# A scan matmul's repeated moving columns: one copy instead of two in the last matmul of each output half

### What does this kernel compute?

```python
def _derivative(q, p, drive, coupling, bias):
    i_couple = jnp.tanh(q) @ coupling.T
    dq = q - q ** 3 / 3.0 - p + drive + i_couple + bias
    dp = EPSILON * (q + ALPHA - BETA * p)
    return (dq, dp)
# _rk4_step: four derivatives, each at a point made from the one before; q and p clipped
# scan over 256 steps of the drive; the trace of q is kept
gate_up = jnp.einsum('bsh,oh->bso', q_trace, w_gu)
gate, up = (gate_up[..., :I], gate_up[..., I:])      # I = 1408
h = jax.nn.silu(gate) * up
y = jnp.einsum('bsi,hi->bsh', h, w_down)
out = x + y / jnp.sqrt(jnp.mean(y * y, axis=-1, keepdims=True) + EPS)
```

### What was edited?

In the matmul that ends a half, both parts of tanh are streamed once, 16 columns in place of 32, into the columns that are read. All others are as before. The number and order of the instructions and all semaphores are the same.

```diff
                         both = tanh_parts == 2
-                        moving = t_in[:, kt, :, :].unsqueeze(2).to_broadcast([P, 2, COPIES, B])
-                        i = nc.tensor.matmul(to if both else to[:, 0], wscan[:, w, part, kt, cols],
+                        copies = 1 if last else COPIES
+                        moving = t_in[:, kt, :, :].unsqueeze(2).to_broadcast([P, 2, copies, B])
+                        i = nc.tensor.matmul(to[:, :, 0:copies] if both else to[:, 0], wscan[:, w, part, kt, cols],
                                              moving if both else moving[:, 0],
                                              start=first, stop=last, skip_group_check=True)
```

### Where does the old version spend its time?

The page is one execution under the profiler, slowest core; times in us unless marked ns, Lnnn a source line. Parts: engine busy times, 40 slices in busy tenths (PEclk is TensorE's granted clock), DMA queues, the critical chain, the costliest instruction groups (busy, mean ns, idle before and its releaser), DMA issues.

```text
span 1501.7 us, 90826 instructions
## 1 busy us (share of the span) xinstructions
PE 1429.6 (95%) x37025; PEld 1399.2 (93%) x37025; DVE 1449.4 (97%) x11277; ACT 719.2 (48%) x4836; POOL 12.5 (1%) x39
## 2 busy tenths in 40 slices
PE   2477999999999999999999999999999999999998
PEld 0366999999999999999999999999999999999998
DVE  6999999999999999999999999999999999999991
ACT  2144445445454554545455454555455555545541
POOL 0000000000000000000000000000000000000000
PEclk9999999999999999999999999999999999999999
DMA  9200000000000000000000000000000000000000
GB/s 222 50 7 14 4 8 7 9 20 4 25 4 22 7 6 23 4 25 4 22 8 5 24 4 25 4 22 8 4 25 4 25 4 22 8 4 25 4 22 22
DMA packets 11942, 28.41 MB, mean 19 GB/s; under 512 B 1537, under 2 KB 5889, under 8 KB 11393
## 3 DMA queue, kind: packets, MB, share of 16 engines
q1 hardware_dynamic: 11522, 22.60, 6.0%
HBM read 18.40 MB, written 4.19 MB: 15 GB/s over the span
## 4 chain that ended last, share of the span: by engine, by line
PE 88%; DVE 8%; issue 0%; ACT 0%; POOLq 0%; DVEq 0%; POOL 0%; ACTq 0%
PE scan_ps L538 51%; PE gu_ps L301 22%; PE y_ps L313 14%; DVE th L610 1%; DVE q_stage L648 1%; DVE with_q L604 1%; DVE q_sq L614 1%; DVE scan_ps L622 1%; DVE q_stage L646 1%; DVE q_cub L617 1%; DVE p_part L604 1%; DVE with_p L604 0%; DVE q_raw L648 0%; DVE q_raw L646 0%; DVE hist L633 0%
## 5 line engine op out<-in xcount | busy, mean ns | idle before, releaser
L538 PE MATMUL scan_ps<-th,wscan 128*128 128x32 f16 (+1 forms) x32768 | 1006.1, 175 | 31.4 <-ACT th L576 31.1
L538 PEld LDWEIGHTS scan_ps<-th,wscan 128*128 128x128 f16 x32768 | 924.6, 96 | 49.1 <-ACT th L576 40.0
L576 ACT ACTIVATE th<-q_stage 128x16 f16<-128x16 f32 x1536 | 318.7, 207 | 524.3 <-DVE q_stage L646 524.3
L301 PE MATMUL gu_ps<-hist,wffn 128*128 128x128 f32 x2816 | 503.1, 284 | 0.0
L301 PEld LDWEIGHTS gu_ps<-hist,wffn 128*128 128x128 f32 x2816 | 393.8, 192 | 0.0
L610 DVE TENSOR_TENSOR th<-t,th 128x16 f16<-128x16 f32 x2048 | 357.9, 175 | 0.4 <-ACT t L578 0.2
L313 PE MATMUL y_ps<-wffn,h 128*128 128x128 f32 x1408 | 323.6, 313 | 0.0
L578 ACT ACTIVATE t<-q_stage 128x16 f32<-128x16 f32 x1536 | 306.2, 199 | 0.0
L313 PEld LDWEIGHTS y_ps<-wffn,h 128*128 128x128 f32 x1408 | 209.5, 189 | 0.4 <-DVE h L329 0.4
L576 ACT ACTIVATE th<-q_raw 128x16 f16<-128x16 f32 x512 | 106.2, 208 | 202.1 <-DVE q_raw L646 174.8
L379 ACT ACTIVATE sum_r<-dr,constant 128x64 f32<-128x64 f32 x528 | 174.3, 333 | 18.1 <-DMA dr<-drive 18.1
(11 more groups left out here) (36 smaller groups left out, 554.8 us busy)
## 6 DMA issues: line engine op xcount, KB each, us to landing
raw<-packed SPq DMA_DIRECT2D x11, 768.0 KB, 11.6
dr<-drive SPq DMA_DIRECT2D x34, 128.0 KB, 2.7
xres<-x SPq DMA_DIRECT2D x16, 256.0 KB, 3.5
out<-osb SPq DMA_DIRECT2D x16, 256.0 KB, 2.9
coup<-coupling_t SPq DMA_DIRECT2D x1, 1024.0 KB, 13.0
sc<-scales SPq DMA_DIRECT2D x1, 33.0 KB
q_raw<-cond_t SPq DMA_DIRECT2D x1, 16.0 KB, 5.6
bias<-bias_t SPq DMA_DIRECT2D x1, 2.0 KB, 6.2
```

The source lines that it names most:

```text
L301: i = nc.tensor.matmul(gu_ps[b][:, half * P:(half + 1) * P], wffn[:, u, j * P:(j + 1) * P], hist[1 - f.parity][:, kt].rearrange("p t b -> ...
L538: i = nc.tensor.matmul(to if both else to[:, 0], wscan[:, w, part, kt, cols], moving if both else moving[:, 0], start=first, stop=last, sk ...
L576: nc.scalar.activation(th[s % 2][:, c, 0, :], q[:, c, :], ACT.Tanh, scale=1.0 / S).then_inc(now.tanh_hi, 1)
```

### How fast was the old version?

| what | value |
|---|---|
| time before, median of 3 | 1503.43 us (1503.01 to 1503.76) |
| the profiled execution's own time | 1503.53 us |
| its span | 1501.7 us |
| TensorE busy | 1429.6 us (95%) |
| VectorE busy | 1449.4 us (97%) |
| ScalarE busy | 719.2 us (48%) |
| granted TensorE clock, mean | 0.999 of full speed |
| chain that ended last | TensorE 88%, VectorE 8% |
| scan matmuls, from first to last | 60.2 to 1463.4 us |
| one stage's 32 scan matmuls, at 703.76 us | 1.00 us |
| VectorE reductions of the first half, idle before them for TensorE | 0.7 us in all, 2 times |

### What was expected?

TensorE was taken as never idle in the steady stretch, so only earlier results it waits for count. 1503.4 - 0.4 (first 64 stages) - 1.7 (other 960) = 1501.3 us, between 1496.8 and 1503.8 in 8 cases of 10.

### Faster or slower?

About level: a run takes 0.22% less time than it did.

| | before | after |
|---|---|---|
| time, median of 10 runs | 1503.71 us (1503.01 to 1504.88) | 1500.47 us (1499.85 to 1501.06) |
| span of the profiled execution | 1501.7 us | 1498.6 us |
| ratio after / before | | 0.9978, 95% interval 0.9969 to 0.9987 |

The change makes the kernel 3.2 us faster. That is 0.22%, and the interval of the ratio does not reach 1.

The account below looks back on a forecast made before the run.

Parts of the forecast that it names:

- The likeliest case named: Whole kernel: time within 0.2% of before, chance 0.55; faster by over 0.2% had 0.40, slower by over 0.2% 0.05.
- No gain in TensorE's pace: Runs of 32 scan matmuls on TensorE: they overlap, some 27 ns apart, and their spacing was expected not to follow 16 columns.
- The step that was mis-sized: First reduction in the 960 stages with feed-forward work: 480 x 3.5 ns = 1.7 us less.
- the 7 ns: The two shortened matmuls of a stage: 170 ns in place of 177, so VectorE's reductions can start 7 ns earlier.
- The half out of reach: Half of the 960 stages with feed-forward work: counted as bound by VectorE, with no gain.
- The step that was missing: VectorE's second reduction: it can start 7 ns earlier, but only the first was put on the stage-to-stage loop; no term.
- The first block: First 64 stages, without feed-forward work: the first reduction waits for TensorE, so 64 x 7 ns = 0.4 us less.
- The other side: Feed-forward work and waits meet less well in some stages, 3 ns a stage, 1506.4 us; slower by over 0.2% had 0.05.

### Why was the prediction right, and where it missed?

**The outcome.** 1501.3 us was predicted, with 1496.8 to 1503.8 us as the range; 1500.47 us was measured, 3.2 us faster than before. The time lies in the range. The likeliest case named was a change within 0.2% (0.55), with faster by more than that at 0.40; the ratio is 0.9978, just over that bound, and its interval (0.9969 to 0.9987) lies on both sides of it. The range also held no change at all, so the time alone bears out little; what follows judges the steps.

**The main cause: the last matmul of each half ends sooner, and matmuls of the next stage wait for what it releases.** The scan's 1024 stages are one chain, and the results of a stage are picked up by two reductions on VectorE, each released by one matmul, the 24th and the 32nd of the stage's 32. With the change made only in the matmul that releases the first reduction, the kernel took 1501.78 us against 1504.01 us, 2.2 us less. Made only in the one that releases the second, it took 1502.73 us, 1.3 us less; by the times alone that could be nothing (ratio 0.9985 to 1.0002), but in the trace 952 of the 960 stages with feed-forward work, whose pace is even within 0.5 ns, are 1.2 us shorter. Lengthened in place of shortened, from 32 to 64 columns, the first cost 9.0 us (1512.96 us) and the second 5.1 us (1509.13 us). About 3.6 of the 9.0 us are not a wait of VectorE: behind a 64-column matmul the next eight matmuls of the stage took 204 ns in place of 200. The prediction had this mechanism for the first reduction.

Averages over the traces show where TensorE gets the time back. With feed-forward work, the distance from a stage's last scan matmul to the next stage's first does not change (552 ns in two of the four kinds of stage, before and after): feed-forward matmuls fill it. The distance from the first to the 24th falls, from 590 to 586 ns in these two kinds and from 626 to 622 ns in a third. There TensorE waits for the second low part of tanh, which starts 599 ns behind the end of the first reduction in these two kinds, and the 22nd matmul starts 95 to 96 ns behind the end of that low part, before and after.

**No gain in TensorE's pace: right.** The prediction said that fewer columns would not bring matmuls closer together. The windows view of the kernel before shows it (us, then TensorE's busy time and the matmuls in flight in the window, granted clock, DMA share, GB/s), with 16-column matmuls in the first window and 32-column ones in the second:

```profile
1001.20:1001.25 0.05, 0.05 (x9) 1.00 0.40 82
...
1001.50:1001.55 0.05, 0.05 (x9) 1.00 0.90 164
```

Nine are in flight in 50 ns in both, and with durations near 0.175 us that is (0.175 + 0.05) / 9 = 25 ns from one to the next, for either form. The Trainium skill, "TensorE: Matmul & The Clock Gate", section "Back-to-back issue gap", gives about 25 ns as the smallest distance for 1 to 64 columns at the upper clock level. This trace agrees for 16 and 32 columns; behind a 64-column matmul the next one started 28 ns later on average, and there the measurement decides. So the second copy costs nothing while matmuls follow each other, and costs its columns in the one matmul whose end somebody waits for.

**The step that was mis-sized: the first reduction in the stages with feed-forward work, 1.7 us.** A Runge-Kutta step has four stages, and the four kinds differ in what VectorE does in them. The prediction took half of the 960 stages as out of reach, as VectorE's own work releases the reduction there, and half of the 7 ns as lost in the rest. Shortening the first half's matmul alone gave 2.3 us in 952 stages. The half out of reach was right: from the start of the 24th matmul to the start of tanh the averages stay in the first and the fourth kind of stage (482 to 483 ns and 468 to 470 ns). In the second and third kind they fall from 456 to 450 ns and from 455 to 451 ns. So 4.6 of the 7 ns came through there, not 3.5, and 476 stages x 4.6 ns = 2.2 us.

The starts of VectorE's instructions hide this. The prediction read a reduction that starts right behind its neighbour as held back by VectorE. In the kernel before, the reduction of the second and third kind ends 421 ns behind the start of the 24th matmul (standard deviation 0.6 ns over 474 stages), whether it plainly waits (start at 214 ns, duration 208 ns) or starts right behind its neighbour: then it starts at 215 to 222 ns and takes 206 down to 201 ns. So its end follows TensorE in all of these stages. With 32 columns more the end is at 434 to 435 ns, 13 ns later. With 16 columns less it is at 417 and 418 ns, 5 and 3 ns sooner, most durations are down to about 201 ns, and the end no longer follows the matmul closely: VectorE's own pace takes over, and that is where the rest of the 7 ns goes. The Trainium skill, "Perfetto Trace Analysis", section "Per-engine timelines", has the reported window of a VectorE instruction begin after its semaphores are satisfied. The trace agrees, as none of these 474 reductions starts sooner than 212 ns behind the matmul, where the plain waits end. Why the duration shrinks as the start moves later, these records do not show.

**The step that was missing: the second reduction.** The prediction put only the first reduction on the loop and gave the second no term in the sum. It has one: 1.2 us in the 952 stages with only its matmul shortened. Its result releases VectorE's square, and in the first stage of a Runge-Kutta step a feed-forward product often stands between the two (163 of 237 times). The timeline of VectorE after the change shows such a stage:

```profile
1002.86 0.21 DVE L649 TENSOR_REDUCE q_stage<-scan_ps 128x16 f32<-128x48 f32 x1
1002.98 0.28 DVE L329 SCALAR_TENSOR_TENSOR h<-gu_ps,silu 128x128 f32<-128x128 f32 x1
1003.18 0.18 DVE L615 SCALAR_TENSOR_TENSOR q_sq<-q_stage 128x32 f32<-128x32 f32 x1
```

VectorE then comes late to the low parts of tanh that TensorE waits for. Averaged over the trace of the kernel before, the second low part starts 67 ns behind the end of its tanh in the stage that follows, against 32 to 34 ns in the other three kinds. With the second matmul alone shortened it is 62 ns, and the way from the first to the 24th matmul falls from 626 to 622 ns; with it lengthened they are 78 ns and 634 ns. The distance from one first reduction to the next falls there by 4.5 ns, and changes by less than 1 ns in the other three kinds of stage. The product is a part of it and not all: the gain is 5.3 ns where the product stands in between and 2.7 ns where it does not. No run took the product away.

**The first block: the size was off, and both halves are needed.** This block has no feed-forward work. 64 stages at 7 ns, 0.4 us, were forecast, from the first reduction alone. Both matmuls shortened gave 10 ns a stage (82.4 to 81.8 us in 60 stages), and either one alone gave nothing (82.4 and 82.5 us). So two loops have the same length there, one through each reduction: to shorten the kernel both have to be shortened. With only the first shortened, the second low part of tanh starts 613 ns behind the end of the first reduction, where it was 601: what the first loop gained is lost again in a wait for the other. With the second lengthened alone, the block took 84.0 us, 27 ns more a stage, so to lengthen one is enough. The prediction had taken the 7 ns from means over the whole run; here the reductions start 13 ns sooner behind the start of a matmul that has 16 columns less, and 6 to 7 ns sooner in the other blocks.

**How close the sum came.** The terms forecast were 0.4, 1.7 and nothing for the second reduction, 2.1 us in all. The traces of before and after show 0.6 us in the first block and 3.2 us in the 952 stages. Of that, 0.3 us was given back in the eight stages between and about 0.4 us by a later start of the scan (65.7 us against 65.3), which leaves the 3.1 us by which the spans differ. The missing term is about half as large as the main one; the total came near because both terms are small against the kernel, not because the sum was complete.

**The other side did not come.** The prediction named 1506.4 us as the way to slower, by waits that meet less well when reductions shift. Of the four kinds of stage with feed-forward work none became longer, averaged over the trace; they fell by 6.4, 2.5, 3.6 and 1.1 ns.

### What carries over to other kernels?

In a chain of small products, split the cost of a matmul's columns in two: pace, which here did not change between 16 and 32 columns but did with 64, and the delay of the last one before a semaphore, which changed in both cases. Look at every consumer of a result, not only the one that looks last, and try both at once: where two loops are equally long, shortening either alone shows nothing. Back-to-back starts on the consumer do not prove that its releaser has slack; see whether its end keeps a fixed distance from the releaser (here 421 ns in 474 stages). And a matmul made longer as a test can also delay the matmuls behind it, so it is no exact mirror of one made shorter.

### What did the hardware show that was not expected?

The granted clock of the profile reads 1.00, the 2.4 GHz level, from the first stage on, but the matmuls of the first block do not fit it. The groups by form in the run with four copies in the first half's last matmul, from 62 to 148 us, the first block:

```profile
L539 PE MATMUL scan_ps<-th,wscan 128*128 128x32 f16 x1175 | 44.6, 189 | 0.0
...
L539 PE MATMUL scan_ps<-th,wscan 128*128 128x64 f16 x62 | 13.3, 214 | 0.0
```

The same from 160 to 1460 us:

```profile
L539 PE MATMUL scan_ps<-th,wscan 128*128 128x32 f16 x17918 | 635.0, 177 | 0.1
...
L539 PE MATMUL scan_ps<-th,wscan 128*128 128x64 f16 x943 | 178.3, 189 | 0.0
```

And the windows view of that run for the first stretch (us, TensorE busy and matmuls, granted clock, DMA share, GB/s):

```profile
62.00:148.00 86.00, 65.51 (x1980) 1.00 0.02 5
```

32 more columns take 214 - 189 = 25 ns in the first stretch and 189 - 177 = 12 ns in the second; at 1.2 GHz they would take 32 / 1.2 = 26.7 ns, at 2.4 GHz 13.3 ns. Ends of matmuls are modelled, but the stages bear it out: the 32 columns made each stage of the first block 27 ns longer, and 16 fewer in both halves made it 10 ns shorter, more than the 6.7 ns that 16 columns take at the upper level. The traces also hold no record of the clock before 151.6 us (kernel before), so the 1.00 that the view gives ahead of it rests on none. So the first block ran at the lower level, with TensorE idle ahead of each stage (busy 65.51 of 86.00 us), whatever the granted clock there says; behind it, with feed-forward matmuls between the stages and TensorE busy for 1299.76 of 1300.00 us, the columns fit the upper one. The Trainium skill, "TensorE: Matmul & The Clock Gate", section "Single matmul latency", has the duration grow by one column at the clock of the moment, N / 1.2 or N / 2.4; the differences in both stretches agree within 2 ns.

The rise came at a different moment in each trace: the first clock record stands at 151.6 us before the change and at 154.7 us after it. The groups by form from 152 to 155 us show it, first in the kernel before, then after:

```profile
L538 PE MATMUL scan_ps<-th,wscan 128*128 128x32 f16 x48 | 1.7, 177 | 0.0
...
L539 PE MATMUL scan_ps<-th,wscan 128*128 128x32 f16 x36 | 1.3, 188 | 0.0
```

Each is from one trace, so whether the change has a part in it is open. The 952 stages that are compared above start behind it in every trace.
